# Between two batches of an attention stage: one store a quarter, an earlier stack load, and the last rows' transposes moved into the next features

**Trace summary.** The page is one execution under the profiler, slowest core; times in us unless marked ns, Lnnn a source line. Parts: engine busy times, 40 slices in busy tenths (PEclk is TensorE's granted clock), DMA queues, the critical chain, the costliest instruction groups (busy, mean ns, idle before and its releaser), DMA issues. The chain is left out here.

```text
span 2309.6 us, 25591 instructions
## 1 busy us (share of the span) xinstructions
PE 1934.5 (84%) x7956; PEld 1054.0 (46%) x7956; DVE 1716.8 (74%) x2363; ACT 1258.1 (54%) x1646; POOL 1225.2 (53%) x651
## 2 busy tenths in 40 slices
PE   5699879977997899889988998899876678998984
PEld 3335534643464345333324333433332235887873
DVE  4984498369826952699999999999989995333887
ACT  3873486258526741566654666466644334664663
POOL 2601351054106210278879899989986774223664
PEclk9899989999998999999998999999999999999997
DMA  6510641073007311688888988998899993223442
GB/s 163 138 37 0 156 108 29 0 198 76 19 19 182 74 37 47 69 313 282 287 287 295 308 289 262 317 318 283 266 289 377 331 327 132 98 97 106 138 136 79
DMA packets 182695, 402.63 MB, mean 174 GB/s; under 512 B 49454, under 2 KB 78384, under 8 KB 181410
## 3 DMA queue, kind: packets, MB, share of 16 engines
q1 hardware_dynamic: 170530, 371.10, 52.2%
q0 software_dynamic: 12032, 29.90, 4.5%
HBM read 356.30 MB, written 45.51 MB: 174 GB/s over the span
## 5 line engine op out<-in xcount | busy, mean ns | idle before, releaser
L1191 POOL TENSOR_TENSOR late<-late,rows 128x1024 f32<-128x1024 f32 x256 | 603.2, 2365 | 146.7 <-DVE late L1668 135.3
L1841 PE MATMUL m_Q<-late,ident_m 128*128 128x512 f32 x1024 | 526.6, 646 | 153.1 <-POOL late L1191 113.8
L1668 DVE TENSOR_TENSOR_SCAN late<-m_Q,late 128x1024 f32<-128x1024 f32 x256 | 586.3, 2290 | 45.1 <-ACT m_Q L1377 16.6
L1377 ACT ACTIVATE m_Q<-late,acol 128x1024 f32<-128x1024 f32 x256 | 286.1, 1118 | 362.8 <-DVE late L1668 360.6
L1841 PEld LDWEIGHTS m_Q<-late,ident_m 128*128 128x128 f32 x1024 | 194.3, 202 | 452.5 <-POOL late L1191 260.5
L1661 DVE TENSOR_TENSOR late<-m_Q,rows 128x1024 f32<-128x1024 f32 x256 | 307.2, 1200 | 12.8 <-DMA rows<-bc_s 12.6
L290 POOL TENSOR_TENSOR qkh<-early,qkh 128x1024 bf16<-128x1024 f32 x16 | 33.9, 2130 | 287.4 <-ACT qkh L561 287.4
L456 DVE SCALAR_TENSOR_TENSOR early<-early,work 128x1024 f32<-128x1024 f32 x128 | 155.9, 1218 | 25.2 <-ACT early L598 22.7
L1900 PE MATMUL m_Q<-late 128*128 128x128 f32 x1248 | 159.0, 282 | 8.0 <-DVE m_so L1696 0.8
L1900 PEld LDWEIGHTS m_Q<-late 128*128 128x128 f32 x1248 | 148.5, 194 | 32.7 <-issue 31.0
L606 ACT ACTIVATE early<-early 128x1024 f32<-128x1024 f32 x128 | 134.8, 1053 | 47.4 <-DVE early L461 46.1
(11 more groups left out here) (231 smaller groups left out, 3375.1 us busy)
## 6 DMA issues: line engine op xcount, KB each, us to landing
rows<-bc_s SPq DMA_DIRECT2D x512, 512.0 KB, 5.7
rows<-st_s SPq DMA_DIRECT2D x64, 384.0 KB, 5.7
st_s<-qkh SPq DMA_DIRECT2D x128, 96.0 KB, 2.4
r_s<-late SPq DMA_DIRECT2D x39, 256.0 KB, 2.0
rows<-st_s SPq DMA_DIRECT2D x32, 256.0 KB, 6.5
xin<-in_x SPq DMA_DIRECT2D x4, 1024.0 KB, 10.2
xres<-in_x SPq DMA_DIRECT2D x4, 1024.0 KB, 7.2
mx_s<-s SPq DMA_DIRECT2D x4, 1024.0 KB, 4.5
```

The source lines that it names most:

```text
L1191: nc.gpsimd.tensor_tensor(pr[:, n % NH, :], h[:, n % NH, :], cb[:, n % NCB, :], ALU.mult).then_inc(pr_ok, 1)
L1377: A(dA[:, :], dt[:, (b * KI + m) % 2, :], ACT.Exp, scale=acol[:, m, i % NS:i % NS + 1]).then_inc(dA_ok, 1)
L1668: v_.tensor_tensor_scan(h[:, n % NH, :], dA[:, :], dB[:, n % 2, :], 0.0, ALU.mult, ALU.add).then_inc(h_ok, 1)
L1841: ins = mm(half(Y, c), ident[:, :], half(pr[:, n % NH, :], c), start=False, stop=(n % NS == NS - 1), skip_group_check=True)
```

**Old kernel.**

| | us |
|---|---|
| median of 3 runs | 2309.3 (2305.63 to 2316.83) |
| the profiled execution's own time | 2311.29 |
| its span | 2309.6 |
| busy: PE / DVE / ACT / POOL | 1934.5 / 1716.8 / 1258.1 / 1225.2 |

**Task.**

```python
# x: [4, 1024, 256]
def _L0_attn_ref(x, proj_mat, wq, bq, ...):
    x2 = _layer_norm(x, ln1_g, ln1_b)
    q = (x2 @ wq + bq).reshape(B, L, 16, 16)      # k and v alike
    # features: cos and sin of q, k times proj_mat (16 x 128) / 4
    qp = _fourier_kernel(q, proj_mat); kp = _fourier_kernel(k, proj_mat)
    kv = jnp.einsum('blhm,blhd->bhmd', kp, v)
    attn = jnp.einsum('blhm,bhmd->blhd', qp, kv)
    x = x + attn.reshape(B, L, 256) @ wo + bo
    h = jax.nn.relu(_layer_norm(x, ln2_g, ln2_b) @ w1 + b1)
    return x + (h @ w2 + b2)

xn = _layernorm(x)
s = _L0_attn_ref(xn, ...)
g = _silu(_L0_ffn_ref(xn, ...))        # r, k, v products with a shift by one row
x = x + s * g
xn = _layernorm(x)                     # the "last rows" of a batch here
s = _L1_attn_ref(xn, ...)              # a state-space scan: the second stage
g = _silu(_L1_ffn_ref(xn, ...))        # two experts of eight, chosen by gate_W
x = x + s * g
```

**Modification.** The store of a quarter becomes one transfer in place of eight, the layout in DRAM has the three parts behind the channel, and the stack load of a unit is four transfers in place of three; the first load stands ahead of the second quarter's store. The remainders of the two key quarters stand inside the norm's statistics, the transposes of the last rows and the gate logits behind four of the next batch's features (`PREVIOUS`), and the second value product ahead of the second query product. The residual's load and the store of the turned rows stand later on SyncE. In the second stage some sigmoids of ScalarE stand ahead of evictions.

```diff
+PREVIOUS = {2: ("xn", 0), 4: ("xn", 1), 7: ("gl",), 12: ("gate",)}
-PRE = [("t", i) for i in range(4)] + [("k", 0), ("k", 1), ("v", 0), ("q", 0), ("q", 1), ("v", 1)]
+PRE = [("t", i) for i in range(4)] + [("k", 0), ("k", 1), ("v", 0), ("q", 0), ("v", 1), ("q", 1)]
...
+        if b and s in PREVIOUS:
+            jobs.append((b - 1, PREVIOUS[s]))
...
-        seq += [(b, j) for j in body()]
-        n = [(b + 1, j) for j in PRE] if b + 1 < B else []
-        if not n:
-            seq += [(b, ("mx", m)) for m in range(2 * KD)]
-        seq += n[0:8] + [(b, ("xn", 0)), (b, ("xn", 1))] + n[8:9] + [(b, ("gl",))] + n[9:] + [(b, ("gate",))]
+        seq += body(b)
+        if b + 1 < B:
+            seq += [(b + 1, j) for j in PRE]
+        else:
+            seq += [(b, j) for j in [("mx", m) for m in range(2 * KD)] + [("xn", 0), ("xn", 1), ("gl",), ("gate",)]]
...
-        lgT = xr[0:E, 0, :]
+        lgT = xres[0:E, 0:4, :].rearrange("p t d -> p (t d)")
...
+        def rest(q):
+            return fc[:, q, :] if q < 3 else aT[:, 0, :]
...
-                for r in range(P // DH):
-                    load(prj[DH * r:DH * r + DH, :], g["proj"], p_in)
+                for s in range(3):
+                    for p in (0, 3 * DH):
+                        load(prj[p + s:p + 3 * DH:3, :], g["proj"], p_in)
+                for s in range(2):
+                    load(prj[(6 + s) * DH:(7 + s) * DH, :], g["proj"], p_in)
...
                 def parts_out(b, q):
                     sp.wait_ge(lo_ok, b * 4 + q + 1)
-                    for hd in range(8):
-                        sp.dma_start(g["st_s"][q, hd].rearrange("s c t -> c s t"), parts[DH * hd:DH * hd + DH, q % 2, :, :]).then_inc(part_out[q % 2], 16)
+                    sp.dma_start(g["st_s"][q].rearrange("h c s t -> (h c) s t"), parts[:, q % 2, :, :]).then_inc(part_out[q % 2], 16)
 
                 def unit_in(b, u):
 
-                    if u == 0:
-                        sp.wait_ge(part_out[0], (b * 2 + 1) * 128)
-                    elif u >= 2:
+                    if u % 2 == 0:
+                        q = u // 2
+                        sp.wait_ge(part_out[q % 2], (b * 2 + q // 2 + 1) * 16)
+                    if u >= 2:
                         sp.wait_ge(rr_ok, b * 32 + 4 * (u - 2) + 4)
-                    heads = g["st_s"][u // 2, u % 2 * 4:u % 2 * 4 + 4].rearrange("h s c t -> (s c) h t")
-                    for p, n in STACK:
-                        sp.dma_start(stack[p:p + n, u % 2, :, :], heads[0:n]).then_inc(st_in[u % 2], 16)
+                    heads = g["st_s"][u // 2, u % 2 * 4:u % 2 * 4 + 4]
+                    for p in (0, 3 * DH):
+                        sp.dma_start(stack[p:p + 3 * DH, u % 2, :, :], heads.rearrange("h c s t -> (c s) h t")).then_inc(st_in[u % 2], 16)
+                    for s in range(2):
+                        p = (6 + s) * DH
+                        sp.dma_start(stack[p:p + DH, u % 2, :, :], heads[:, :, s, :].rearrange("h c t -> c h t")).then_inc(st_in[u % 2], 16)
+
+                def first_units(b):
+
+                    parts_out(b, 0)
+                    unit_in(b, 0)
+                    parts_out(b, 1)
+                    unit_in(b, 1)
+
+                def turned_out(b):
+                    sp.wait_ge(xnT_ok, b * NC_ + NC_)
+                    sp.dma_start(g["xn1T_s"][b], kr[:, :, :]).then_inc(stored, 16)
...
                 def batch(b, last):
 
-                    for i in range(2):
-                        sp.wait_ge(part_out[i], (b * 2 + 2) * 128)
-                    sp.dma_start(xres[:, :, :], tokens(g["x"][b])).then_inc(xres_in, 16)
+                    unit_in(b, 2)
+                    if b:
+                        turned_out(b - 1)
+                    unit_in(b, 3)
                     if not last:
                         sp.wait_ge(tr_ok, b * 6 + 4)
                         sp.dma_start(xin[:, :, :], tokens(g["x"][b + 1])).then_inc(xin_in, 16)
-                    for u in range(2, 8):
+                    unit_in(b, 4)
+                    if b:
+                        sp.wait_ge(lg_ok, b)
+                    sp.dma_start(xres[:, :, :], tokens(g["x"][b])).then_inc(xres_in, 16)
+                    for u in range(5, 8):
                         unit_in(b, u)
...
                     if not last:
-                        parts_out(b + 1, 0)
-                        parts_out(b + 1, 1)
-                        unit_in(b + 1, 0)
-                        unit_in(b + 1, 1)
+                        first_units(b + 1)
                     sp.wait_ge(xh_ok, b * 2 * TB + 2 * TB)
                     sp.dma_start(tokens(g["xn1_s"][b]), xh[:, :, :]).then_inc(stored, 16)
                     if not last:
                         parts_out(b + 1, 2)
                         parts_out(b + 1, 3)
-                    sp.wait_ge(xnT_ok, b * NC_ + NC_)
-                    sp.dma_start(g["xn1T_s"][b], kr[:, :, :]).then_inc(stored, 16)
-
-                parts_out(0, 0)
-                parts_out(0, 1)
-                unit_in(0, 0)
-                unit_in(0, 1)
+                    else:
+                        turned_out(b)
+
+                first_units(0)
...
                     low(b, 2)
+                    value_bias(b, 1)
                     low(b, 3)
-                    value_bias(b, 1)
...
                     if b:
-                        pool.wait_ge(lg_ok, b)
+                        pool.wait_ge(out_ok, b * 2)
                     else:
                         pool.wait_ge(proj_split, 1)
+                    pool.wait_ge(lo_ok, b * 4 + 4)
...
-            def layer_norm_stats(v_, link, src, ready=None):
+            def layer_norm_stats(v_, link, src, ready=None, between=None):
...
+                if between:
+                    between(0)
                 link(TB)
...
+                if between:
+                    between(1)
                 link(1)
...
                     wait_full(dv, b, name, m)
                     dv.wait_ge(hi_ok, b * 4 + q + 1)
-                    if q == 3:
-                        dv.wait_ge(lo_ok, b * 4 + 1)
-                    v_.scalar_tensor_tensor(fc[:, q % 3, :], slot(b, name, m)[:, :], cols[:, "qk".index(name), m:m + 1], parts[:, q % 2, 0, :],
+                    v_.scalar_tensor_tensor(rest(q), slot(b, name, m)[:, :], cols[:, "qk".index(name), m:m + 1], parts[:, q % 2, 0, :],
                                             ALU.add, ALU.subtract).then_inc(r1_ok, 1)
+
+                def gate_logits(b):
+                    wait_full(dv, b, "gate")
+                    v_.tensor_copy(g["lg"][:, bass.ds(b * TB, TB), :],
+                                   slot(b, "gate")[:, 0:TB * E].rearrange("p (t e) -> p t e", t=TB)).then_inc(lg_ok, 1)
...
+                        if b and s == 14:
+                            gate_logits(b - 1)
...
-                        if s == 0:
-                            dv.wait_ge(lo_ok, b * 4 + 4)
+                        if s < 3:
+                            dv.wait_ge(lo_ok, b * 4 + s + 1)
...
-                    if not last:
-                        remainder(b + 1, 0)
-                        remainder(b + 1, 1)
-                    layer_norm_stats(v_, link, s1)
+                    if last:
+                        layer_norm_stats(v_, link, s1)
+                    else:
+                        layer_norm_stats(v_, link, s1, between=lambda q: remainder(b + 1, q))
                     normalise(v_, xh, s1, xh_ok)
                     if not last:
                         remainder(b + 1, 2)
                         remainder(b + 1, 3)
-                    wait_full(dv, b, "gate")
-                    v_.tensor_copy(g["lg"][:, bass.ds(b * TB, TB), :],
-                                   slot(b, "gate")[:, 0:TB * E].rearrange("p (t e) -> p t e", t=TB)).then_inc(lg_ok, 1)
+                    if last:
+                        gate_logits(b)
...
                     high(0)
+                    middle(0)
                     high(1)
-                    middle(0)
                     middle(1)
                     values(0)
                     high(2)
-                    if b:
-                        normed(b - 1)
                     middle(2)
+                    values(1)
                     high(3)
-                    if b:
-                        logits(b - 1)
                     middle(3)
-                    values(1)
-
-                def normed(b):
-                    for c in range(NC_):
-                        copy_transposed(b, "xn", c, lambda k: kr[:, k, c * CH:(c + 1) * CH], xnT_ok)
+
+                def normed(b, c):
+                    copy_transposed(b, "xn", c, lambda k: kr[:, k, c * CH:(c + 1) * CH], xnT_ok)
...
+                        if b and s in (2, 4):
+                            normed(b - 1, s // 2 - 1)
+                        elif b and s == 7:
+                            logits(b - 1)
...
                     by_token(b, ("v", 0), tokens_of(x2T, 0), wv)
```

(83 more changed lines are left out.)

**After the run.** The kernel now needs 1.4% less time.

| | before | changed |
|---|---|---|
| median, us | 2309.49 (4 runs, 2305.63 to 2316.83) | 2277.32 (4 runs, 2272.1 to 2281.82) |
| ratio, 95% interval | | 0.9857 [0.984, 0.9873] |
| the profiled execution's own time, us | 2311.29 | 2274.25 |
| its span, us | 2309.6 | 2272.5 |

The kernel is 32.2 us faster, 1.4%. The forecast was 17 us, with a range of 2274 to 2309 us.

A forecast was written before the change was run, and what follows sets the result against it. Between first-stage batches no engine is full; a chain across all of them sets the pace. Three boundaries at 5.1 us each (9.4 won, 4.3 given back) and about 2 us from the first batch sum to 17 us: 2292 us, range 2274 to 2309.

The forecast's parts named there:

- TensorE's program order holds the first feature back, by the old batch's jobs: Between first-stage batches: TensorE reaches the first feature matmul only after last rows' transposes and gate logits; no separate size given.
- The features start 9.4 us earlier: At a first-stage batch boundary: features start near 270.6 us, 9.4 us earlier, with transposes and logits out of the chain.
- The new chain goes by the store and the stack load: At the boundary: first store lands near 257 us, load issued by 259, second store lands near 266, then 4.6 us work.
- The remainders inside the norm fill VectorE's waits: At the boundary: remainders of the two key quarters fill VectorE's waits inside the norm; no separate size given.
- 4.3 us a batch are given back in the features: In the features: ScalarE's moved evictions, about 3.3 us, and four extra jobs in the work buffers cost 4.3 us.
- The way to a slower kernel: In the features: four jobs each hold the rotation 2.9 us, losing 11.6 us; about 2314 us; chance of over 0.5% slower 0.10.
- The first batch brings 2 us: In the first stage's first batch: its store and load bring about 2 us.
- The second stage's new order is worth nothing: In the second stage: the reordered ScalarE work was taken as zero.

**Why the direction was right and the size half.**

The main cause of the 32.2 us is the order of work between two batches. Four jobs of the old batch (two transposes of its normed rows, its gate logits and their turning) no longer stand ahead of the new batch's first feature on TensorE and ScalarE. With these jobs put back, the second value product behind the second query product with them, and all transfers as changed, the kernel took 2295.2 us in place of 2277.3, and the boundary (residual sum to first rounding of a feature) 34.2 us in place of 27.0, where it was 37.1 before the change.

- *TensorE's program order holds the first feature back, by the old batch's jobs.* Right: 7.2 of the 10.1 us that a boundary lost went with them.
- *The features start 9.4 us earlier.* Right in size: 9.9, 10.0 and 10.3 us. As the next step was wrong, this was partly luck.
- *The new chain goes by the store and the stack load.* This step failed, though its times were close. The forecast put the second store's landing 23 us behind the residual sum (266 less 242.9); ScalarE was released by it 22.5 us behind (260.92 less 238.43). Two errors nearly cancelled there: the stack load went out 13.0 us behind the residual sum where 16.1 were reckoned, and the store landed 9.5 us behind the issue of that load where 7 were. And the store is not what holds the start: ScalarE waited only 0.5 to 0.7 us for it. With the old transfers put back, eight stores a quarter and the load behind the second store, the boundary stayed at 26.4 to 27.1 us. ScalarE waited 3.5 us for the first store again, without effect on the boundary, and did not wait for the second, but came to the last query eviction at 21.7 us all the same, because it first waited for the remainder that VectorE forms after the norm. The start hangs on the norm, that remainder, and the evictions behind it: with the normalising 1.9 us later the boundary was 1.0 to 1.2 us longer. The transfers run beside this chain, and are nearly as long.
- *The remainders inside the norm fill VectorE's waits.* Right, and small: that later normalising came from putting them ahead of the norm again, and 1.0 to 1.2 us a boundary is all it cost.
- *4.3 us a batch are given back in the features.* This is the term that was mis-sized: 0.7, 1.7 and 1.8 us, 4.1 in all where 12.9 were subtracted. The bare price of the four jobs is not below 4.3 us: with GpSimd's work in the features cut short, they lengthened the features by 5.6 to 6.8 us. In the full kernel VectorE already lost time there to GpSimd: with the jobs put back its 0.69 us integer operation took 4.96 us once in each of the three batches while GpSimd added a bias, and 2.51 us with the jobs inside; its mean over the kernel was 988 and 879 ns. Delay by the jobs (6.2 us on the mean) and delay by GpSimd (7.9 us) come to 9.5 us together, not to 14; each is from one run. The way to a slower kernel, each job holding the buffers for a whole feature and 11.6 us lost a batch, did not come about.
- *The first batch brings 2 us.* It brought 4.5: its features start 2.8 us earlier and take 1.7 us less. It has no old batch beside it, so the jobs have no part in it. The forecast had the gain from the store and the load; with the old transfers put back its residual sum came only 1.1 us later. The start of its features lies at 54.1 to 56.5 us in the profiled executions that share the changed transfers and the full load of GpSimd, so part of the 2.8 us may be scatter; what brought the rest is open.
- *The second stage's new order is worth nothing.* Right: with the old order it took 1395.1 us behind the last residual sum, and 1395.5 with the new.

The sum was short by 8.8 us in the giving back, 2.5 in the first batch and 2.1 at the boundaries; these make 30.7 us up to the last residual sum, and the rest of 32.2 is within the scatter of the later stages. Of the 2.8 us a boundary that were won even with the jobs put back, 2.1 go with the earlier norm: TensorE's transposes waited for the normalised rows in both kernels, and started 19.5 us behind the residual sum before the change and 17.4 us with the jobs put back. The remaining 0.7 us are open: transfers and remainders were each undone alone with the jobs moved, never together with the jobs back, and the value product's place and the later transfers of the residual and of the turned rows were not undone by themselves.

**What to carry to other kernels.**

Where a chain crosses all engines at a boundary between batches, look first for work of the old batch that stands in program order ahead of the new one's first operation; moving it took a fifth off this boundary, while sixteen DMA issues cut to two took nothing off it once the jobs had moved, as they ran beside a chain that was as long. Price the moved work in its new place together with the stalls that are there already: two delays that overlap cost less than their sum, here 9.5 us for 14. A transfer's landing that coincides with a release is not yet the cause; put the late transfer back and see whether the start moves.

**What the runs showed of the hardware.**

VectorE's 128x1024 int32 operation between SBUF tiles takes 0.69 us, but 4.96 us when it starts 0.1 us into a 4.52 us GpSimd addition and 2.51 us when it starts 2.9 us into one of 4.85 us; both times it ends 0.55 us behind GpSimd. Even 128x8 steps of the norm, 0.17 us, took 1.99 to 2.30 us beside a GpSimd addition and ended 0.02 to 0.03 us behind it. The rounding that reads one operand from PSUM stayed at 1.20 to 1.22 us throughout.

The Trainium skill, "SBUF — State Buffer", section Terms, describes a port pair that VectorE and GpSimd share, held exclusively for a full instruction, so that "the loser fully blocks". The trace agrees beside GpSimd's additions: in the changed kernel each of the 20 integer operations that started inside one ended 0.55 to 0.56 us behind it, wherever it started. Beside GpSimd's multiplications by a column it does not, and the measurement decides: 29 of the 32 integer operations that started inside one took 0.69 to 0.70 us and ended before it did.

With GpSimd's work cut to 64 rows and one tile the features without the four jobs shrank from 108.7 to 100.8 us, so about 8 us a batch were these stalls (the integer operations alone lost 8.6 us less); with the jobs inside it was only 3.3 us (110.3 to 107.0).
